# Key scaling, class logits, row sums and a PSUM copy moved in a vision tower's attention

**Profiler page.** The page is one execution under the profiler, slowest core; times in us unless marked ns, Lnnn a source line. Parts: engine busy times, 40 slices in busy tenths (PEclk is TensorE's granted clock), DMA queues, the critical chain, the costliest instruction groups (busy, mean ns, idle before and its releaser), DMA issues.

```text
span 343.8 us, 8286 instructions; the slowest of 8 cores (338.6 to 343.8 us)
## 1 busy us (share of the span) xinstructions
PE 280.8 (82%) x2923; PEld 201.8 (59%) x2923; DVE 268.6 (78%) x810; ACT 242.4 (71%) x618; POOL 202.5 (59%) x182
## 2 busy tenths in 40 slices
PE   2698175789886789887999987799998899989865
PEld 1698163355554467564777665466866577866522
DVE  5799998575975877996896799679767888755685
ACT  4799354054976698986777999676889998567323
POOL 7499992036599296497378649526763874352020
PEclk9999999998996799998999999699999989889978
DMA  7997022470242363324334232434452264264000
GB/s 161 251 318 225 0 71 73 56 52 3 63 61 61 65 91 86 72 63 77 68 72 93 63 78 48 92 34 91 92 96 61 65 94 92 63 124 94 0 31 31
DMA packets 76689, 28.63 MB, mean 83 GB/s; under 512 B 72404, under 2 KB 74712, under 8 KB 76520
## 3 DMA queue, kind: packets, MB, share of 16 engines
q1 hardware_dynamic: 76504, 28.07, 38.3%
q10 hardware_dynamic: 144, 0.03, 0.0%
HBM read 9.21 MB, written 2.10 MB: 33 GB/s over the span
## 4 chain that ended last, share of the span: by engine, by line
PE 33%; DVE 21%; ACT 17%; issue 11%; POOL 4%; SPq 1%; DMA 1%; DVEq 0%; ACTq 0%; POOLq 0%
PE bank L1561 7%; ACT i_e L1726 6%; PE bank L1637 5%; DVE i_scaled L1859 5%; ACT turning L1821 3%; PE bank L1503 3%; DVE i_g L2089 3%; PE bank L1576 3%; PE bank L1522 2%; PE bank L1585 2%; ACT i_kt L1776 2%; ACT i_qt L1771 1%; PE bank L515 1%; DVE i_bn L1845 1%; PE bank L1700 1%
## 5 line engine op out<-in xcount | busy, mean ns | idle before, releaser
L1472 POOL TENSOR_TENSOR k_w<-i_e,k_w 128x512 f16<-128x512 f32 x64 | 74.0, 1159 | 73.1 <-ACT k_w L1743 67.2
L1726 ACT ACTIVATE i_e<-bank,i_nb,i_rq 128x256 f32<-128x256 f32 x128 | 71.2, 566 | 9.6 <-DVE i_scaled L1859 9.5
L1859 DVE TENSOR_SCALAR_CACHE_REDUCE i_scaled<-bank,i_nrq,i_nru 128x256 f32<-128x256 f32 x128 | 64.0, 538 | 4.6 <-PE bank L1503 4.5
L1561 PE MATMUL bank<-k_w,i_xnt 128*128 128x512 f16 x192 | 51.5, 410 | 7.4 <-ACT i_ce L1790 5.1
L1743 ACT ACTIVATE k_w<-i_e 128x512 f16<-128x512 f32 x64 | 40.3, 629 | 1.5
L1522 PEld LDWEIGHTS bank<-i_v,k_w 128*128 128x128 f16 x768 | 30.4, 102 | 10.3 <-issue 8.5
L1561 PEld LDWEIGHTS bank<-k_w,i_xnt 128*128 128x128 f16 x192 | 18.4, 104 | 28.6 <-ACT i_ce L1790 5.9
L1522 PE MATMUL bank<-i_v,k_w 128*128 128x64 f16 x768 | 35.0, 199 | 0.0
L1637 PE MATMUL bank<-k_wo,d_w_t 128*128 128x256 f32 x128 | 32.0, 392 | 0.0
L1503 PE MATMUL bank<-i_kt,i_qt 64*128 64x256 f16 x384 | 28.9, 287 | 2.2 <-ACT i_e L1726 2.1
L1417 POOL TENSOR_TENSOR i_rk<-i_ss,k_half 128x16 f32<-128x16 f32 (+1 forms) x9 | 23.6, 2618 | 8.8 <-DVE i_ss L2018 8.7
(11 more groups left out here) (279 smaller groups left out, 639.6 us busy)
## 6 DMA issues: line engine op xcount, KB each, us to landing
k_w<-wkv SPq DMA_DIRECT2D x2, 1024.0 KB, 15.3
d_w_t<-wqk_t SPq DMA_DIRECT2D x1, 2048.0 KB, 23.8
k_w<-wq SPq DMA_DIRECT2D x1, 1024.0 KB, 9.2
k_wo<-wo SPq DMA_DIRECT2D x1, 1024.0 KB, 27.3
tokens<-turning SPq DMA_DIRECT2D x4, 256.0 KB, 2.1
k_w<-k_w SPq DMA_TRANSPOSE x64, 2.8
out<-x_all SPq DMA_DIRECT2D x4, 256.0 KB, 2.3
x_all<-tokens SPq DMA_DIRECT2D x16, 48.0 KB
```

What stands on the lines that cost most here:

```text
L1472: pool.tensor_tensor(lo, e[h % EXP_BUFS][:, :, :], hi, ALU.subtract).then_inc(s["plo_ready"], 1)
L1561: last = mm(bank[:, :], xnt16[:, i, c, t * P:(t + 1) * P], wt.w16[j][:, c, col:col + 512], start=(n == 0), stop=(n == 5))
L1726: run(e[h % EXP_BUFS][:, t, :], score_bank(b, h)[:, t * SEQ:(t + 1) * SEQ], ACT.Exp, scale=rq[b.parity][:, t, h:h + 1], bias=nb[:, t, h:h ...
L1859: ts(scaled[t][:, :], score_bank(b, h)[:, t * SEQ:(t + 1) * SEQ], nrq[:, t, h:h + 1], nru[:, t, h:h + 1], ALU.mult, ALU.min, accum_out=nb[ ...
```

**Starting point.**

- time, median of 3 runs: 347.26 us (346.77 to 349.34)
- the profiled execution: 345.64 us, span of its slowest core 343.8 us
- PE, DVE, ACT, GpSimd (POOL) busy: 280.8, 268.6, 242.4, 202.5 us
- share of the span: 82, 78, 71, 59%
- exponentials, L1726: 128 of 566 ns
- reads of ACT's accumulator, L1726: 128 of 206 ns
- sum with the class term, L1874: 16 of 537 ns
- its inverse, L1879: 16 of 195 ns
- copy of the turned second normalisation, L2067: 4 of 685 ns on DVE

**Reference program.**

```python
xn = ln_w * (x - mean) / sqrt(var + 1e-5) + ln_b
q = xn @ Wq
k, v = split(xn @ Wkv, 2)                  # 16 heads of 64
q, k = rmsnorm(q) * 8 * q_gamma, rmsnorm(k) * 8 * k_gamma
attn = softmax(q @ k.T)                    # per head, 257 x 257
h = h + (attn @ v) @ Wo                    # heads joined again
s = layernorm(h) @ Win + bin_              # 64 channels
g = (relu(s[..., None] * W1 + b1) * W2).sum(-1) + b2
h = h + g @ Wout + bout
```

**Modification.** The row sums no longer come from ACT's accumulator: the values have a column of ones for each head (zero in the low part), written once by GpSimd, so that each value product has 65 columns, the last of which is the row sum. As four heads of 65 columns in two tiles do not fit into a bank, a bank now holds two heads, and sum, inverse and product are done for each pair, one behind the other. In image 0 GpSimd scales the second half of the keys in the slot of their root, and the affine step of its first normalisation moves from slot 7 to slot 10 with a semaphore of its own. The class logits (`lc`) of an image move from slot -4 to slot 0 of the next front, behind `xt`, `k00` and `k01`; their maximum, exponential and sum move to slots 0, 2 and 3 (as before for the last image). The copy of `z2t` from PSUM goes from DVE to ACT.

```diff
-NEXT_FRONT = [("lc", -4, "act"), ("xt", -4, "dve"), ("k00", -3, "act"), ("k01", -2, "act"), ("qt0", 2, "dve"),
+NEXT_FRONT = [("xt", -4, "dve"), ("k00", -3, "act"), ("k01", -2, "act"), ("lc", 0, "act"), ("qt0", 2, "dve"),
...
-SCALE_SLOTS = [(1, 7)] + [(3, 10)] * (BATCHES - 1)
+SCALE_SLOTS = [(1, 6)] + [(3, 10)] * (BATCHES - 1)
...
-LC_MAX_SLOT, LC_EXP_SLOT, LC_SUM_SLOT = -4, -3, -2
+CLASS_STEPS = [(None,) * 3] + [(0, 2, 3)] * (BATCHES - 1) + [(-4, -3, -2)]
...
-FIRST_AFFINE_SLOT = 7
+FIRST_AFFINE_SLOT = 10
...
-        ("pt", 5, "dve"), ("wo", 9, "dve"), ("z2t", 11, "dve"), ("s", 12, "act"), ("y", HEADS + 10, "dve")]
+        ("pt", 5, "dve"), ("wo", 9, "dve"), ("z2t", 11, "act"), ("s", 12, "act"), ("y", HEADS + 10, "dve")]
...
-        v = two("v", [P, 2, TT, INNER], F16)
+        v = two("v", [P, 2, TT, HEADS, DH + 2], F16)
...
+            for par in range(2):
+                for i in range(2):
+                    pool.memset(v[par][:, i, :, :, DH:DH + 1], 1.0 - i).then_inc(s["sum_columns_set"], 1)
...
-                if h % 4 == 0:
-                    wait(pe, s["o_copied"], b, GROUPS, h // 4 - 1)
+                if (b.add, h) == (0, 0):
+                    pe.wait_ge(s["sum_columns_set"], 4)
+                if h % 2 == 0:
+                    wait(pe, s["o_copied"], b, PAIRS, h // 2 - 1)
...
-                        lo = (t * 4 + h % 4) * DH
-                        last = mm(value_bank(h // 4)[:, lo:lo + DH], turned_probs[:, i, t, k, :],
-                                  v[b.parity][:, j, k, h * DH:(h + 1) * DH], start=(n == 0), stop=(n == 5))
+                        lo = (t * 2 + h % 2) * (DH + 1)
+                        last = mm(value_bank(h // 2)[:, lo:lo + DH + 1], turned_probs[:, i, t, k, :],
+                                  v[b.parity][:, j, k, h, 0:DH + 1], start=(n == 0), stop=(n == 5))
...
-                        scale=rq[b.parity][:, t, h:h + 1], bias=nb[:, t, h:h + 1],
-                        accum_out=esum[:, t, h:h + 1]).then_inc(s["exp_done"], 1)
+                        scale=rq[b.parity][:, t, h:h + 1],
+                        bias=nb[:, t, h:h + 1]).then_inc(s["exp_done"], 1)
...
+            def output_pair(b, p):
+
+                cols = slice(2 * p, 2 * p + 2)
+                wait(dve, s["av_done"], b, HEADS, 2 * p + 2)
+                wait(dve, s["ecls_ready"], b, GROUPS, p // 2 + 1)
+                tt(den[:, :, :], pair_values(p)[:, :, :, DH], ecls[:, :, cols], ALU.add).then_inc(s["group_step"], 1)
+                wait(dve, s["group_step"], b, 2 * PAIRS, 2 * p + 1)
+                nc.vector.reciprocal(rinv[:, :, cols], den[:, :, :]).then_inc(s["group_step"], 1)
+                wait(dve, s["group_step"], b, 2 * PAIRS, 2 * p + 2)
+                tt(o[:, :, p * P:(p + 1) * P].rearrange("p t (h d) -> p t h d", d=DH), pair_values(p)[:, :, :, 0:DH],
+                   rinv[:, :, cols].unsqueeze(3).to_broadcast([P, TT, 2, DH]), ALU.mult).then_inc(s["o_copied"], 1)
...
-                if slot == AV_LAG - 1 and started:
-                    output_group(b + -1, GROUPS - 1)
-                elif slot % 4 == (AV_LAG - 1) % 4 and slot > AV_LAG and not last:
-                    output_group(b, (slot - AV_LAG - 3) // 4)
+                if slot % 2 == 1 and slot < AV_LAG and started:
+                    output_pair(b + -1, (HEADS + slot - AV_LAG) // 2)
+                elif slot % 2 == 1 and slot > AV_LAG and not last:
+                    output_pair(b, (slot - AV_LAG) // 2)
```

More of the change, by code:

```diff
@@ L960 @@
 BACK = [("ot0", -3, "act"), ("ot1", -2, "act"), ("ot2", 0, "act"), ("ot3", 4, "act"),
-        ("pt", 5, "dve"), ("wo", 9, "dve"), ("z2t", 11, "dve"), ("s", 12, "act"), ("y", HEADS + 10, "dve")]
+        ("pt", 5, "dve"), ("wo", 9, "dve"), ("z2t", 11, "act"), ("s", 12, "act"), ("y", HEADS + 10, "dve")]
 LAST_BACK = [("ot0", -6, "act"), ("ot1", -3, "act"), ("ot2", 0, "act"), ("ot3", 4, "act"),
-             ("pt", 4, "dve"), ("wo", 5, "dve"), ("z2t", 8, "dve"), ("s", 9, "gates"), ("y", 11, "dve")]
+             ("pt", 4, "dve"), ("wo", 5, "dve"), ("z2t", 8, "act"), ("s", 9, "gates"), ("y", 11, "dve")]
 BACKS = [BACK] * (BATCHES - 2) + [BACK[:-1] + [("y", HEADS + 6, "dve")], LAST_BACK]
@@ L1266, in image_program @@
         e = [sb(f"e{i}", [P, TT, SEQ]) for i in range(EXP_BUFS)]
-        esum = sb("esum", [P, TT, HEADS])
         earg = sb("earg", [P, TT, HEADS])
         ecls = sb("ecls", [P, TT, HEADS])
-        den = sb("den", [P, TT, 4])
+        den = sb("den", [P, TT, 2])
         rinv = sb("rinv", [P, TT, HEADS])
@@ L1290, in image_program @@
         g = two("g", [P, P])
-        names = ["first_rk_ready", "first_kn_ready", "first_rq_ready", "var_ready", "rstd_ready", "z_ready", "xn_ready", "front_ready",
+        names = ["first_rk_ready", "first_kn_ready", "first_rq_ready", "var_ready", "rstd_ready", "z_ready", "xn_ready", "first_xn_ready", "front_ready",
                  "front_copied_act", "front_copied_dve", "xnt_split", "square_ready", "square_summed", "qsquare_ready", "mean_ready", "rk_ready",
@@ L1299, in image_program @@
                  "z2_ready", "hb_ready", "relu_ready", "gate_summed", "gates_ready", "back_step",
-                 "group_step",]
+                 "group_step", "sum_columns_set"]
         s = {n: sem("i_" + n) for n in names}
@@ L1325, in score_bank, with value_bank, pair_values @@
             return psum[(b.add * HEADS + h) % SCORE_BANKS]
-        def value_bank(q):
-            return psum[VALUE_BANKS[q % 2]]
+        def value_bank(p):
+            return psum[VALUE_BANKS[p % 2]]
+        def pair_values(p):
+            return value_bank(p)[:, 0:TT * 2 * (DH + 1)].rearrange("p (t h d) -> p t h d", t=TT, d=DH + 1)
         def nth(b, h):
@@ L1400, in pre_work, with affine @@
                     wait(pool, s["z_ready"], b, TT, TT)
-                    affine(b)
-            def affine(b):
+                    affine(b, s["xn_ready"])
+            def affine(b, ready):
                 wn, bnn = (t[:, :].unsqueeze(1).to_broadcast([P, TT, DIM]) for t in (wt.ln_w, wt.ln_b))
@@ L1407, in affine @@
                 step.settle()
-                pool.tensor_tensor(xv, xv, bnn, ALU.add).then_inc(s["xn_ready"], 1)
+                pool.tensor_tensor(xv, xv, bnn, ALU.add).then_inc(ready, 1)
             def root(b, half, which, dst, heads_of, ready):
@@ L1435, in front_work @@
             def front_work(b, slot):
-                if b.add == 0 and slot == FIRST_AFFINE_SLOT:
-                    front.wait_ready(pool, b, "xt")
-                    affine(b)
                 if b.add == 0 and slot == RQ_SLOTS[0][0]:
@@ L1453, in front_work @@
                         root(b, half, 1, rq[b.parity], heads_of, s["rq_ready"])
+                if b.add == 0 and slot == FIRST_AFFINE_SLOT:
+                    front.wait_ready(pool, b, "xt")
+                    affine(b, s["first_xn_ready"])
             def back_work(b, slot):
@@ L1544, in front_job @@
                     if b.add:
-                        wait(pe, s["xn_ready"], b, 1, 1)
+                        wait(pe, s["xn_ready"], b, 1, 0)
                     else:
@@ L1612, in front_job @@
                     front.wait_copied(pe, b, "pc")
-                    wait(pe, s["xn_ready"], own, 1, 1)
+                    if own.add:
+                        wait(pe, s["xn_ready"], own, 1, 0)
+                    else:
+                        pe.wait_ge(s["first_xn_ready"], 1)
                     for c in range(LC):
@@ L1662, in back_job @@
                             front.wait_copied(pe, At(f), job)
-                    wait(pe, s["o_copied"], b, GROUPS, j + 1)
+                    wait(pe, s["o_copied"], b, PAIRS, 2 * j + 2)
                     for pr in range(2):
@@ L1672, in back_job @@
                     if b.add == BATCHES - 1:
-                        wait(pe, s["o_copied"], b, GROUPS, GROUPS)
+                        wait(pe, s["o_copied"], b, PAIRS, PAIRS)
                     for t in range(TT):
@@ L1760, in front_job @@
                         half, t = int(name[1]), int(name[2])
-                        run(v[par][:, 0, t, half * 512:half * 512 + 512], bank[:, :], ACT.Copy).then_inc(s["xhi_ready"], 1)
+                        run(v[par][:, 0, t, half * 8:half * 8 + 8, 0:DH], heads(bank[:, :]), ACT.Copy).then_inc(s["xhi_ready"], 1)
                     elif name[0] == "q":
@@ L1801, in back_job @@
                     return
+                if name == "z2t":
+                    run(yt[:, :, :].rearrange("p c t -> p (c t)"), bank[:, :], ACT.Copy).then_inc(s["back_copied_act"], 1)
+                    return
                 j = int(name[2])
@@ L1824, in front_work @@
             def front_work(b, slot):
-                if slot == LC_EXP_SLOT and b.add > 0:
+                if slot == CLASS_STEPS[b.add][1]:
                     front_job(b, "lc")
@@ L1868, in class_key_argument @@
                     tt(earg[:, :, cols], nb[:, :, cols], nru[:, :, cols], ALU.subtract).then_inc(s["arg_ready"], 1)
```

(15 more changed lines are left out.)

**Predicted.** The prediction took no single engine as the limit: PE, DVE and ACT were busy 82, 78 and 71%. It summed 347.3 - 3 - 4 - 3 + 2 = 339 us, made 340 for overlapping savings, with a range of 334 to 345.5 us.

**Effect.** New time over old: 1.0157, so slower.

The changed kernel took 352.21 us (median of 4 runs, 351.19 to 353.13), beside 347.25 for the kernel before: a ratio of 1.0157, with a 95% interval of 1.0109 to 1.0205. It is slower by 1.6%, where 340 us were predicted.

The account below looks back on a forecast made before the run.

Parts of the forecast that it names:

- The second half of the keys of image 0 comes earlier: Image 0, GpSimd's key scaling: keys about 6 us earlier, PE's 3.36 us idle time goes, limited to a 3 us gain.
- PE's 5.1 us of waiting for the class exponential go: Class logits at three image boundaries: moved four slots later, they no longer stand ahead of the next keys, 4 us gained.
- The exponential without its accumulator saves 0.17 us a head: ACT's exponentials in the attention loop: 11 us of ACT saved in all, a quarter on the path, 3 us gained.
- DVE's work by pairs gives back 2 us: DVE's sum, inverse and product: work stays level, but waits for values come twice as often and steps are linked, 2 us lost.
- The strongest way to the other side: DVE's linked steps and value waits delay maxima 0.4 us at 32 pairs, 13 us: 350 us; slower by over 1%: 0.06.

**Why the prediction was wrong.**

**The main cause.** A gain to 340 us was predicted, and the changed kernel took 352.21 us where 347.25 stood. The class sum, four small steps on DVE, was moved to a point where GpSimd scales keys in SBUF and where the copy of the second queries waits behind it. There it took 2.13 us from its start to that copy, where the same steps took 0.70 us with GpSimd out of the way, and at the first image boundary PE idled 2.43 us at once. The changed kernel took 1.0144 times the kernel before when it was timed again; with GpSimd's scaling of the keys one slot later, and nothing else touched, 1.0012, timed beside it. With the class sum behind the copies in its slot it took 1.0001, and with the class logits, their maximum, exponential and sum back in their old slots 0.9917.

**How 2 us became 6.** From head 8 of image 0 to the first head of image 1 the changed kernel took 32.3 us where 26.2 stood, the largest single loss. On the cores of five traces with the class sum ahead of the query copy and beside GpSimd (changed kernel twice, row sums put back twice, class logits alone), the time from head 8 of image 0 to image 1 follows the time at the lower clock: 28.2 us plus 0.43 us for each us at the lower level, by a straight line through 32 cores. With the sum behind the copies and no lower clock it is 26.3 us. So about 2 us are direct, and, as an estimate from that line, 10.2 x 0.43 = 4.4 us are the clock's, which fell during PE's idle time or within 1 us of its end and stayed down for 3.4 to 17 us depending on the core. That the idle time alone brings the fall is not shown. With the key scaling a slot later PE idled 1.01 us there, and the clock fell for a median of only 1.7 us in that stretch.

**What each step of the prediction was worth.**

- *The second half of the keys of image 0 comes earlier, worth 3 us.* Right up to there: head 6 of image 0 came 3.7 us earlier, head 8 3.3. How much of it reaches the end is not clear: with the class logits in their old place the kernel took 0.9917 of before with this and the moved copy of the second normalisation, and 0.9935 without the two, and the intervals overlap.
- *PE's 5.1 us of waiting for the class exponential go, worth 4 us.* This is the step that failed. The wait did go, but the prediction priced only what was removed at the old place, and looked at nothing of the new one: what stands behind the moved steps in DVE's queue, and what GpSimd does beside them. PE waited 4.0 us for the query copies instead and 3.5 us for the tokens' split, and the clock came on top. A gain of 4 us was written down where the changed kernel lost 2.4% by this part: 0.9917 of before without it, 1.0157 with it. Nor was the gain there once the harm was taken away. With the sum behind the copies, or with GpSimd's scaling a slot later, the kernel took 1.0001 and 1.0012 of before, no faster than with the class logits in their old place (0.9917). Over all cores and executions the mean span of a core, from its first to its last instruction, is 340.1 to 340.2 us in all three, where the kernel before had 341.2 to 341.3. So, with the harm gone, the term of 4 us came out at about nothing. Part of the wait only changed its name: with the sum behind the copies PE's projections waited 2.7 us on core 1 for the tokens' split, for which they did not wait on that core before.
- *The exponential without its accumulator saves 0.17 us a head, 3 us on the path.* The saving of a head was right in size; how much of it lay on the path was not measured by itself. The timeline of the changed kernel, core 1, ACT:

```profile
112.89 1.02 ACT L1738 ACTIVATE i_e<-bank,i_nb,i_rq 128x256 f32<-128x256 f32 x2 [1.75 <-DVE i_scaled L1874]
113.94 0.63 ACT L1755 ACTIVATE k_w<-i_e 128x512 f16<-128x512 f32 x1
```

  From the first exponential to the copy pass 1.05 us where 1.23 stood (208.15 to 209.38 us), so 0.18 us a head. Two reads of the accumulator, 206 ns each, made 0.41 us of busy time a head, of which more than half was hidden. So estimating from starts was the right reading.
- *DVE's work by pairs gives back 2 us.* Near in size: the start of image 2 took 15.2 to 15.4 us in every kernel with pairs and 12.9 in every one without. Against that the second half of image 3 took 17.8 to 19.1 us with them and 19.3 to 20.6 without. The row sums alone, with the pairs, made the kernel 0.65% faster, 2.3 us, where the prediction's two terms give 1.
- *The strongest way to the other side was the pairs' three linked steps delaying the maxima, 350 us.* The number is near by luck, the reason wrong: the row sums and pairs alone took 0.9935 of before.

**The check that the rows of before allowed.** The trace of the kernel before already held this meeting: the sum of the denominators, a 128 x 8 addition of two operands in SBUF, had a mean of 537 ns and lasted 0.44 to 1.11 us where it began beside one of GpSimd's large steps (128 x 512), and 0.16 us where GpSimd stood idle. The prediction took the mean of 0.54 us for the step's own cost. And at the last image boundary the trace of before had the moved step itself, the product of 16 x 1, at 0.85 us beside GpSimd (core 1):

```profile
281.39 1.16 POOL L1472 TENSOR_TENSOR k_w<-i_e,k_w 128x512 f16<-128x512 f32 x1 [1.38 <-ACT k_w L1743]
281.71 0.85 DVE L2037 TENSOR_TENSOR i_pcc<-i_cse,i_cinv 16x1 f32<-16x1 f32 x1
```

Seen for what they were, these rows would have put a price on a small operation with two operands in SBUF that is moved beside GpSimd.

**What stays open.** The class move alone in the kernel before measured 0.9982 (0.9907 to 1.0057), though its trace lost 6.9 us in the same stretch and its cores were 0.7% slower on average. With the row sums and the pairs put back and the rest as changed, the mean span of a core was 0.2 to 0.7% above before, where the changed kernel's was 1.2% above; why the pairs, harmless by themselves, add to the loss while the class sum costs is not shown. The moved copy of the second normalisation was not tried alone. And with the key scaling a slot later the stretch from head 15 of image 3 to the end took 36.3 us where 33.7 stood. The cores spent 11.5 us of it at the lower clock where 8.7 stood (means), which is part of it; the rest is not explained.

**What to carry to other kernels.**

Price a moved step at its destination: list what stands behind it in the engine's queue, who waits for that, and what GpSimd does in SBUF at that time. A tiny operation on DVE is not cheap because its tile is tiny; here one with two operands in SBUF lasted until GpSimd's instruction had ended. A wait that goes is worth only what separates it from the next wait behind it. And a gap on PE of two microseconds should be priced with the granted clock after it, not by its own length: here 2.4 us of idle time came with 6 us of loss.

**What the runs showed of the hardware.**

DVE steps with two operands in SBUF waited out GpSimd's large instructions. Over all cores of the kernel before, the denominators' sum began within a step of GpSimd of 128 x 512 numbers in 64 cases. It then took 0.44 to 1.11 us and ended 0.02 to 0.03 us after GpSimd's step each time; where GpSimd was idle it took 0.16. The product of 16 x 1 numbers took 0.15 us, and 0.70 to 0.85 us beside such a step, in the kernel before and the changed one. The scaling of 16 x 256 numbers took 1.20 to 1.21 us in 16 of 32 cases of the changed kernel, those in which GpSimd began its second scaling of keys within 0.03 us of it, and 0.33 to 0.34 us in all others.

There were exceptions. Beside GpSimd's roots of the norms (L1417, at most 128 x 16) the denominators' sum kept its 0.16 us in all 32 cases. The reciprocal, with one operand, took 0.15 us for 16 x 1 numbers beside GpSimd as well as without it. And with one operand in PSUM the denominators' sum of the changed kernel took 0.14 to 0.16 us in all 182 cases that began within an instruction of GpSimd. So its sum from PSUM was itself a gain on DVE that was not foreseen. The sum's own row in the kernel before and in the changed one, core 1 (ns min/median/max):

```profile
L1874 DVE TENSOR_TENSOR i_den<-i_esum,i_ecls x16: 158/440/1108, 99.7 to 316.3; 128x8 f32<-128x8 f32 x16
```

```profile
L1890 DVE TENSOR_TENSOR i_den<-bank,i_ecls x32: 144/157/163, 98.8 to 320.0; 128x4 f32<-128x4 f32 x32
```

The Trainium skill's page "SBUF — State Buffer", section "SBUF: two separate sides", says that VectorE and GpSimd share a pair of ports that is locked for a whole instruction, and that, when GpSimd holds it, a VectorE operation with two SBUF inputs or in a 2-port mode waits for it entirely. The traces agree for GpSimd's large steps: 0.70 and 1.21 us beside them, 0.15 and 0.33 with the key scaling moved away, and no effect on the sum with an input in PSUM. They do not agree for the 32 sums beside GpSimd's roots, which also read SBUF: these took 0.16 us.
